# ViT tower on one core: the down-projections, the turn to tokens, the last sum and the output transfer split by chunk

### Which function is being tuned?

```python
h = tok(x)                                    # unfold, einsum with weight, gelu
h = h + attn(layernorm(h))                    # one head, 6 tokens per image
x = layernorm(h)
probs = softmax(x @ gate_w + gate_b)          # 16 experts; the top 2, renormalised -> dispatch
h1 = einsum('bsd,edh->bseh', x, w1)           # hidden size 128
h2 = einsum('bsd,edh->bseh', x, w2)
hidden = silu(h1) * h2
expert_out = einsum('bseh,eho->bseo', hidden, w3)
out = h + einsum('bseo,bse->bso', expert_out, dispatch)
```

### Which lines change?

Each `down` now takes one chunk (192 columns), so there are 16 calls instead of 8. The 8 calls of chunk 0 are set among the last `up` and `spread` calls, two of chunk 1 among the last two `up` calls, and six of chunk 1 after them. ScalarE copies chunk 0 out as soon as its sum is done; its turn to tokens comes after `up(1, 7)`, in the bank `ps_p`. The last sum and the transfer of a chunk follow by themselves, so that there are two transfers of 48 KB.

```diff
@@ -170,6 +170,12 @@
 
         def per_tile(values, width):
             return values.rearrange("p (t a) -> p t a", a=1).to_broadcast([TOK, CHUNK, width])
+
+        def chunk_cols(c):
+            return slice(c * CTOK, (c + 1) * CTOK)
+
+        def out_bank(c):
+            return ps_c[0] if c else ps_p
 
         def up_weights(i, h, p):
             return w12[h * C:(h + 1) * C, i, h * PAIRS + p, :]
@@ -240,9 +246,11 @@
                 sp.dma_start(w12[:, i, :, :], ffn_in[0, :, c0:c0 + EXPERTS * HIDDEN].rearrange(
                     "k (e h) -> k e h", e=EXPERTS)).then_inc(s_w[i], 16)
             sp.dma_start(w3[:], ffn_in[0, :, 2 * EXPERTS * HIDDEN:FFN_COLS]).then_inc(s_w3, 16)
-            sp.wait_ge(res_ready, CHUNKS)
-            sp.dma_start(out_dst, res[:]).then_inc(s_out, 16)
-            sp.wait_ge(s_out, 16)
+            for c in range(CHUNKS):
+                t = slice(c * CHUNK, (c + 1) * CHUNK)
+                sp.wait_ge(res_ready, c + 1)
+                sp.dma_start(out_dst[:, t, :], res[:, t, :]).then_inc(s_out, 16)
+            sp.wait_ge(s_out, 16 * CHUNKS)
 
 
         @block.gpsimd
@@ -433,10 +441,9 @@
             high_part(1)
             silu(6)
             silu(7)
-            act.wait_ge(down_done, 1)
             for c in range(CHUNKS):
-                cols = slice(c * CTOK, (c + 1) * CTOK)
-                nc.scalar.copy(ysum[:, cols], ps_y[:, cols]).then_inc(ysum_ready, 1)
+                act.wait_ge(down_done, c + 1)
+                nc.scalar.copy(ysum[:, chunk_cols(c)], ps_y[:, chunk_cols(c)]).then_inc(ysum_ready, 1)
 
 
         @block.vector
@@ -621,9 +628,6 @@
             residual(0)
             stats_x(0)
             scale_x(0)
-
-            def chunk_cols(c):
-                return slice(c * CTOK, (c + 1) * CTOK)
 
             def best_two(c):
                 dve.wait_ge(logit_done, c + 1)
@@ -708,7 +712,7 @@
                 dve.wait_ge(res_psum, c + 1)
                 dve.wait_ge(h1_ready, CHUNK * (c + 1))
                 nc.vector.tensor_tensor(res[:, t0:t0 + CHUNK, :],
-                                        ps_c[c][0:TOK, 0:CHUNK * C].rearrange("p (t d) -> p t d", t=CHUNK),
+                                        out_bank(c)[0:TOK, 0:CHUNK * C].rearrange("p (t d) -> p t d", t=CHUNK),
                                         h1[:, t0:t0 + CHUNK, :], ALU.add).then_inc(res_ready, 1)
 
 
@@ -921,13 +925,22 @@
                                   start=True, stop=True)
                 last.then_inc(values_up if i else gates_up, 1)
 
-            def down(p):
-                pe.wait_ge(hid_ready, QUADS + p // 2 + 1)
+            def down(c, p):
+                pe.wait_ge(dT_ready, CHUNKS)
+                pe.wait_ge(hid_ready, c * QUADS + p // 2 + 1)
                 for h in range(2):
-                    last = mm(ps_y[h * C:(h + 1) * C, 0:ALL], w3_of(h * PAIRS + p), hid[:, p, h, :],
+                    last = mm(ps_y[h * C:(h + 1) * C, chunk_cols(c)], w3_of(h * PAIRS + p), hid[:, p, h, chunk_cols(c)],
                               start=(p == 0), stop=(p == PAIRS - 1))
                 if p == PAIRS - 1:
                     last.then_inc(down_done, 1)
+
+            def out_tokens(c):
+                pe.wait_ge(ysum_ready, c + 1)
+                for k in range(CHUNK):
+                    t = c * CHUNK + k
+                    last = mm(out_bank(c)[0:TOK, k * C:(k + 1) * C], ysum[:, t * TOK:(t + 1) * TOK], fold2[:],
+                              start=True, stop=True)
+                last.then_inc(res_psum, 1)
 
             def dispatch_to_T(c):
                 pe.wait_ge(disp_ready, CHUNK * (c + 1))
@@ -975,31 +988,29 @@
             up(1, 3)
             up(0, 7)
             spread(5)
+            pe.wait_ge(s_w3, 16)
+            down(0, 0)
             up(1, 4)
+            down(0, 1)
             spread(6)
+            down(0, 2)
+            down(0, 3)
             up(1, 5)
-            pe.wait_ge(s_w3, 16)
-            down(0)
+            down(0, 4)
             spread(7)
+            down(0, 5)
+            down(0, 6)
+            down(0, 7)
             up(1, 6)
-            down(1)
+            pe.wait_ge(ysum_ready, 1)
+            down(1, 0)
+            down(1, 1)
             up(1, 7)
-            down(2)
-            down(3)
-            down(4)
-            down(5)
-            down(6)
-            down(7)
-
-
             pe.wait_ge(fold_ready, 1)
-            for c in range(CHUNKS):
-                pe.wait_ge(ysum_ready, c + 1)
-                for k in range(CHUNK):
-                    t = c * CHUNK + k
-                    last = mm(ps_c[c][0:TOK, k * C:(k + 1) * C], ysum[:, t * TOK:(t + 1) * TOK], fold2[:],
-                              start=True, stop=True)
-                last.then_inc(res_psum, 1)
+            out_tokens(0)
+            for p in range(2, PAIRS):
+                down(1, p)
+            out_tokens(1)
 
 
 def slot_of(i, k):
```

### Where does the old version spend its time?

How to read it: one execution, slowest core, us unless ns; L and a number is a source line. 1 busy time by engine, 2 the same in 40 slices (tenths; PEclk the granted TensorE clock), 3 DMA queues, 4 the chain that set the end, 5 groups by cost and what they waited for, 6 DMA issues and landing times.

```text
span 55.2 us, 1012 instructions
## 1 busy us (share of the span) xinstructions
PE 47.6 (86%) x356; PEld 32.1 (58%) x358; DVE 34.3 (62%) x121; ACT 22.7 (41%) x49; POOL 10.1 (18%) x29
## 2 busy tenths in 40 slices
PE   1999999968985999969998879999999999999620
PEld 0333196747552987845796647896787754443410
DVE  3407448877749655771557858898999997600040
ACT  4407649361070492149929793086245000000300
POOL 4990061000500050019005078000000000000000
PEclk9999999999999999999999999999999999999996
DMA  0699960899992000000000000000000000000003
GB/s 0 121 403 323 373 265 2 178 409 409 439 392 83 0 0 0 0 6 0 0 0 0 0 0 0 0 0 12 0 0 0 0 0 0 12 0 0 0 0 71
DMA packets 1700, 4.83 MB, mean 87 GB/s; under 512 B 544, under 2 KB 672, under 8 KB 1440
## 3 DMA queue, kind: packets, MB, share of 16 engines
q1 hardware_dynamic: 1696, 4.77, 24.0%
HBM read 4.67 MB, written 0.10 MB: 86 GB/s over the span
## 4 chain that ended last, share of the span: by engine, by line
PE 53%; DVE 19%; DMA 8%; ACT 8%; issue 6%; SPq 1%; DVEq 0%
PE ps_d L927 10%; DMA img<-in_img 8%; PE ps_a L759 7%; PE ps_a L919 4%; DVE hid L672 4%; PE ps_c L919 4%; PE ps_p L947 3%; PE ps_b L919 3%; ACT pre L334 2%; DVE xd L664 2%; DVE dT L658 2%; DVE pre L514 2%; PE ps_a L755 2%; PE ps_b L789 2%; DVE u L579 2%
## 5 line engine op out<-in xcount | busy, mean ns | idle before, releaser
L722 PE MATMUL ps_d<-warm 128*128 128x512 bf16 x20 | 8.1, 538 | 1.3 <-DVE warm L461 1.2
L759 PE MATMUL ps_b<-packed,tokw 64*128 64x224 f32 x24 | 5.9, 371 | 0.0
L759 PE MATMUL ps_a<-packed,tokw 64*128 64x224 f32 x24 | 5.7, 365 | 0.1
L927 PE MATMUL ps_d<-hid,w 128*64 128x384 f32 x32 | 5.8, 495 | 0.0
L288 POOL TENSOR_TENSOR rstd<-ve,half_neg 96x2 f32<-96x2 f32 x4 | 2.8, 702 | 15.5 <-DVE ve L529 10.6
L722 PEld LDWEIGHTS ps_d<-warm 128*128 128x128 bf16 x21 | 2.6, 127 | 4.2 <-issue 3.0
L759 PEld LDWEIGHTS ps_a<-packed,tokw 64*128 64x128 f32 x24 | 4.1, 186 | 1.5 <-issue 1.5
L664 DVE TENSOR_TENSOR xd<-ps_p,xT 128x384 f32<-128x384 f32 x8 | 4.4, 551 | 0.8 <-PE ps_p L947 0.7
L439 ACT COPY ysum<-ps_d 128x192 f32<-128x192 f32 x2 | 0.5, 322 | 8.7 <-PE ps_d L927 8.7
L759 PEld LDWEIGHTS ps_b<-packed,tokw 64*128 64x128 f32 x24 | 4.1, 186 | 0.0
L947 PE MATMUL ps_p<-dT,both 40*128 40x384 f32 x8 | 3.5, 437 | 0.7 <-DVE dT L658 0.3
(11 more groups left out here) (162 smaller groups left out, 93.9 us busy)
## 6 DMA issues: line engine op xcount, KB each, us to landing
w<-in_ffn SPq DMA_DIRECT2D x2, 1024.0 KB, 6.0
img<-in_img SPq DMA_DIRECT2D x4, 344.0 KB, 5.0
w<-in_ffn SPq DMA_DIRECT2D x1, 512.0 KB, 7.8
tokw<-in_tokw SPq DMA_DIRECT2D x1, 416.0 KB, 3.3
small<-in_small SPq DMA_DIRECT2D x1, 213.0 KB, 5.0
out_dram<-res SPq DMA_DIRECT2D x1, 96.0 KB, 1.7
```

The costliest lines, as they stand in the source:

```text
L722: mm(free_bank[:, first:first + columns], warm[:, 0:128], warm[:, 0:columns], start=True, stop=True)
L759: last = mm(out_bank[:, 0:CIMG * BLOCKS], tokw2[rows, r, :, :].rearrange("p h d -> p (h d)"), packed[rows, c, r, 0:BLOCKS, :].rearrange("p ...
L927: last = mm(ps_y[h * C:(h + 1) * C, 0:ALL], w3_of(h * PAIRS + p), hid[:, p, h, :], start=(p == 0), stop=(p == PAIRS - 1))
```

### What were the times without the change?

| what | value |
|---|---|
| time, median of 3 runs | 57.1 us (56.85 to 57.24) |
| the profiled execution: its own time, its span | 57.11 us, 55.2 us |
| busy share of the span: TensorE, VectorE, ScalarE, GpSimd | 86%, 62%, 41%, 18% |
| granted TensorE clock from 41.57 us to 53.13 us | 1.00 of full speed |
| DMA issue of the output: 96 KB, from issue to landing | 1.7 us |

### Did it help?

New time over old: 1.0184, so slower.

The changed kernel takes 58.26 us (median; 57.83 to 60.02), the kernel before 57.17 us when timed beside it. The ratio is 1.0184, with a 95% interval of 1.0132 to 1.0235: slower by 0.75 to 1.34 us. Medians are of all executions, while ratios compare only those in the faster of the two states that the executions of a kernel fall into. The profiled execution took 57.92 us with a span of 56.1 us.

The account below looks back on a forecast made before the run. TensorE was taken to set the end from about 41.6 us. Its last `down` ends 0.8 + 0.43, about 1.2 us later; less 0.43 for the turn and 0.1 for the transfer, +0.7 us: 57.8 us, range 56.7 to 58.6.

Parts of the forecast that it names:

- Reading the drain from the kernel before: On TensorE, a change between `up` and `down` calls costs 0.16 to 0.20 us of drain, whatever the width.
- Narrow calls by themselves: On TensorE, the 16 narrow `down` calls stream as long as the 8 wide ones, 5.2 us.
- 13 changes at 0.17 us: On TensorE, in the reordered last stretch of work, some 13 changes of kind cost 2.2 us.
- idle time and drains before: On TensorE from 41.57 to 47.31 us in the kernel before: 1.4 us idle or draining.
- the first turn to tokens: Chunk 0's turn on TensorE, now ahead of the last `down` calls: 0.43 us, half of 0.86.
- The shorter end: Behind the last `down`: half the turn off the end, 0.43 us, and perhaps 0.1 from the smaller last transfer.
- the smaller transfer: At the kernel's end, the smaller last transfer may give 0.1 us.
- Its last products: VectorE's last products come later as `up` calls are held back, but `down` calls of earlier pairs cover them.
- The strongest other way: On TensorE, narrow calls overlap, a change costs 0.05 us: about 56.3 us; faster by over 1% had chance 0.15.

### Why was the prediction right, and where its terms were off?

The prediction was 57.8 us with a range of 56.7 to 58.6, and slower as the likeliest case. Measured were 58.26 us, 1.0184 times the kernel before (1.0132 to 1.0235).

**The main cause.** The new order makes TensorE change 13 times instead of 5 between two kinds of matmul: those whose weights have 64 rows or fewer and 128 columns (the up-projections and the spreading of the dispatch weights), and those with 128 rows and fewer columns (the down-projections and the turn to tokens). Each change costs its path about 0.18 us. Eight more changes are 1.44 us, chunk 0's turn, now ahead of the last down-projections, takes 0.48, and a filled wait gives 0.47 back: 1.45 us of the 1.51 by which the last down-projection ends later. The size was measured as a dose: a 16-column matmul between each two of the last six wide down-projections cost 0.48 us in the shape of an up-projection and 0.12 us in the shape of a down-projection, 1.78 us more for ten changes, or 0.36 for each two, of which up to 0.09 us may be the larger weight load. And the changes were shown to be the cause by taking them away: with the changed kernel's narrow calls put into two runs of eight, the path from the same starting point to the end of the last down-projection was 10.34 us instead of 11.35, and the time was 0.9991 (0.9942 to 1.0040) of the kernel before, with all the rest of the change kept. Whether the rows or the columns make the kind wasn't isolated: six narrow down-projections also took 0.18 us longer ahead of a turn (2.10 us instead of 1.92), which uses 128 rows as they do and 96 columns instead of 64. How much of the 0.18 us is the engine emptying and how much the first weight load behind it wasn't separated either.

The Trainium skill says, in "TensorEngine Tiling (Array Packing)", section "Tiling Modes", under its key properties, that changing the tiling mode, and not just the tile, drains TensorE. The traces agree that changing the shape of the weights costs TensorE time, about 0.18 us here. They also show neighbours that don't pay: an up-projection with 64 rows and 128 columns starts 0.13 us after a spread with 40 rows and 128 columns (44.04 and 44.17 us in the run with two runs of eight), and ahead of a spread it takes 0.62 us (42.15 to 42.77 there), no more than ahead of another up-projection.

**Reading the drain from the kernel before.** The prediction read a change of kind as 0.16 to 0.20 us from four rows: an up-projection took 0.65 us ahead of another and 0.85 ahead of a down-projection, and a down-projection 0.64 in a row and 0.80 ahead of an up-projection. In the changed kernel the same 0.85 recurs with every up-projection ahead of a down-projection or the turn, and a narrow down-projection of 0.32 us takes 0.47, so 0.15 where a wide one lost 0.16. That the price doesn't depend on the width, as the prediction said, is what makes halving the calls dear: the call is half as long, its two changes are not.

**Narrow calls by themselves.** The prediction took them to stream as long as the wide ones. With only the width changed the time was 1.0029 (0.9974 to 1.0083) of the kernel before, and 48 narrow records took 4.12 us where 24 wide ones took 4.09. This term was right.

**What was under-sized.** The prediction had the last down-projection 1.2 us later: 13 changes at 0.17 us make 2.2, less 1.4 us of idle time and drains before, plus 0.43 for the first turn to tokens. It was 1.51 us later. Streaming aside, TensorE lost 2.45 us between 41.56 and 50.74 us in the changed kernel (9.18 us, less 2.6 of up-projections, 3.2 of down-projections, 0.45 of spreads, an estimate, and 0.48 of the turn), 0.19 us for each of the 13 changes, where the prediction had 2.2; and the turn took 0.48 us instead of 0.43. So the price of the changes was 0.25 us short and the turn 0.05, which is the 0.3 us missing. The end gained a little more than predicted, which took some of it back.

**The shorter end.** The prediction gave it 0.43 us for the turn and 0.1 us for the smaller transfer. In the traces the way from the last down-projection to the last transfer's issue fell from 1.73 to 1.32 us, and from there to the end of the span from 2.07 to 1.87 us: 0.41 and 0.20. What the split was good for came about in full, 0.61 us where the prediction had 0.53; it stands against 1.51.

**VectorE.** Its last products came later, as the prediction said (the last one starts at 50.37 us instead of 47.43), and nothing waited for them: the last is done at 51.33 us, and the down-projections of its pairs come last of the six from 50.74 on, at about 52.0 (50.74 and four calls of 0.32). The waits of TensorE that the new order fills, about 0.47 us ahead of one spread in the kernel before, are a real gain, but 0.15 to 0.20 us on each way into and out of a filler eat it.

**The strongest other way** was that calls of different kinds overlap, a change costs only 0.05 us and the time is 56.3 us. The dose rules it out for these two shapes: 0.18 us for a change, and at least 0.13 when the larger weight load is taken off.

Left open: with the turn of chunk 0 put behind the last down-projection, the trace issues the last transfer 0.48 us earlier behind the same starting point, and the span ends as long after it as in the changed kernel (1.88 us, 1.87). The early turn was thus no gain in the trace, but the time's ratio to the kernel before, 1.0140 (1.0018 to 1.0262), doesn't confirm it. The ratio of the run with 64-row matmuls (1.0251, at most 1.0347) is also a little under what its trace shows, and that wasn't followed up.

### What carries over to other kernels?

Before you fill the gaps of TensorE with pieces of other work, look at the shapes of the matmuls: if the filler's weights have other rows and columns than its neighbours', price its way in and out (here 0.18 us each) against the gap that it fills. Read that price from start to start of calls in the trace, once with a neighbour of the same kind and once with one of the other kind. When work has to be split, keep the pieces of one kind together: the same 16 narrow calls cost 1.0 us less of TensorE's path in two runs of eight than when scattered.

### What did the runs show of the hardware that was not expected?

A 16-column matmul in the shape of its neighbours, put between two down-projections, adds 0.12 us to TensorE's path, while in a row of matmuls of 192 columns twice as many calls for the same columns cost 0.03 us in 4.1. So a single small matmul isn't free either, even without a change of kind. And calls that use the same 128 rows can pay at a change as well: six narrow down-projections took 2.10 us ahead of the turn, 0.18 us more than the 1.92 that they stream.
